# Mixture-of-experts stages: the activation written back into its PSUM bank, and the activated rows split from there

**Trace summary.** One profiled execution on the slowest core, in us unless ns is written; L12 is line 12 of the kernel. 1 busy time (PEld: TensorE's weight loads), 2 busy tenths in 40 slices (PEclk: granted clock), 3 DMA queues, 4 the chain that ended last, 5 costly groups with the idle time before them and its releaser, 6 DMA issues. The chain is left out here.

```text
span 2890.0 us, 40909 instructions
## 1 busy us (share of the span) xinstructions
PE 1990.3 (69%) x9952; PEld 1540.8 (53%) x9952; DVE 1639.2 (57%) x3587; ACT 920.0 (32%) x1995; POOL 1739.2 (60%) x1318
## 2 busy tenths in 40 slices
PE   0777776877777698298829866776666048888860
PEld 0566653444434387288717744444445048888860
DVE  7765553555555523266666656666665136666652
ACT  0222220000000034144433355555553034555430
POOL 0588883777777600666541277777772566666656
PEclk9977786677787797599959978888896579999985
DMA  7000002333333500455410033333332345555544
GB/s 296 13 2 2 2 2 92 105 104 105 105 105 105 92 0 0 161 191 193 161 44 19 24 103 108 108 108 108 109 108 31 106 153 197 203 195 191 191 139 118
DMA packets 129054, 303.34 MB, mean 105 GB/s; under 512 B 39469, under 2 KB 79104, under 8 KB 115845
## 3 DMA queue, kind: packets, MB, share of 16 engines
q0 software_dynamic: 65536, 130.82, 17.7%
q1 hardware_dynamic: 43840, 152.01, 14.7%
q10 hardware_dynamic: 19650, 20.21, 2.1%
HBM read 256.29 MB, written 46.27 MB: 105 GB/s over the span
## 5 line engine op out<-in xcount | busy, mean ns | idle before, releaser
L804 PE MATMUL p_part<-edge_rows,one_hot 128*125 128x256 f32 x1664 | 627.2, 493 | 300.0 <-DVE one_hot L692 123.8
L804 PEld LDWEIGHTS p_part<-edge_rows,one_hot 128*125 128x125 f32 x1664 | 324.8, 229 | 564.7 <-DVE one_hot L692 208.7
L636 POOL DMA_INDIRECT edge_rows<-xn_d,gather_idx x416 | 393.6, 946 | 164.6 <-issue 123.6
L636 POOL DMA_INDIRECT edge_rows<-xj_d,gather_idx x416 | 394.3, 948 | 136.5 <-issue 118.5
L1228 POOL TENSOR_TENSOR w_lo_e<-w_raw_early,w_hi_e 128x2048 fp32r<-128x2048 f32 x72 | 331.4, 4620 | 122.7 <-ACT w_hi_e L1190 122.7
L342 POOL DMA_INDIRECT edges_d<-scatter_rec,scatter_idx x200 | 288.9, 1445 | 147.4 <-issue 138.3
L1264 DVE CAST h_hi_e<-hidden_e 128x512 fp32r<-128x512 f32 x192 | 232.7, 1212 | 107.5 <-ACT hidden_e L1211 107.5
L739 DVE TENSOR_TENSOR node_sums<-node_sums,p_part 125x256 f32 x416 | 175.1, 421 | 196.2 <-PE p_part L804 193.4
L1281 PE MATMUL p_Y_e<-w_hi_e,h_hi_e 128*128 128x256 f32 x768 | 233.9, 305 | 67.3 <-DVE h_lo_e L1266 53.7
L531 PE MATMUL p_sorted<-hot_tile,hot_row 125*128 125x416 f32 x800 | 226.2, 444 | 76.6 <-ACT hot_tile L368 50.8
L1211 ACT ACTIVATE hidden_e<-p_H_e,bias_e 128x256 f32<-128x256 f32 x384 | 161.2, 471 | 340.8 <-DVE h_lo_e L1266 175.4
(11 more groups left out here) (304 smaller groups left out, 3896.2 us busy)
## 6 DMA issues: line engine op xcount, KB each, us to landing
w_raw_early<-in_f_w SPq DMA_DIRECT2D x78, 1024.0 KB, 5.0
w_raw_e<-in_f_w SPq DMA_DIRECT2D x24, 1024.0 KB, 4.9
rows_e<-rows_d SPq DMA_DIRECT2D x50, 256.0 KB, 2.7
rows_d<-zero_rows SPq DMA_DIRECT2D x24, 512.0 KB, 9.8
y_d<-out_rows_e ACTq DMA_DIRECT2D x48, 256.0 KB, 3.1
edge_rows<-xn_d,gather_idx POOLq DMA_INDIRECT x416, 2.7
edge_rows<-xj_d,gather_idx POOLq DMA_INDIRECT x416, 2.8
bias_e<-in_f_b SPq DMA_DIRECT2D x50, 132.0 KB, 2.3
```

The lines of the kernel that those rows point to most:

```text
L636: g.indirect_dma_start(out=rows[:, s, :], out_offset=None, in_=table, in_offset=bass.IndirectOffsetOnAxis(ap=idx[:, s // QT, s % QT:s % QT ...
L804: nc.tensor.matmul(part[s % 4][0:P, 0:D], hot[:, s, :], rows[:, s, 0:D], start=True, stop=True).then_inc(summed, 1)
```

**Old kernel.**

| what | value |
|---|---|
| time, median of 3 | 2890.81 us (2888.51 to 2893.5) |
| span of the profiled execution | 2890.0 us |
| TensorE busy | 1990.3 us (69%) |
| VectorE busy | 1639.2 us (57%) |
| GpSimd busy | 1739.2 us (60%) |
| ScalarE busy | 920.0 us (32%) |

**Computes.**

```python
# layer 0: capacity 489 rows for each expert, rows in buf[e]
hmid = jax.nn.relu(jnp.einsum('ecd,edf->ecf', buf, w1) + b1[:, None, :])
ybuf = jnp.einsum('ecf,efd->ecd', hmid, w2) + b2[:, None, :]
# layer 1: two experts for each of 3125 rows
h = jax.nn.gelu(xf @ W1[e] + b1[e], approximate=False)
out = out + w_dense[:, e:e + 1] * (h @ W2[e] + b2[e])
```

**Patch.** The two `hidden` buffers in SBUF go away. ScalarE writes the activated block over the block that it read, in the same PSUM bank. VectorE makes the high and low halves from the PSUM bank. The first product goes round three banks (HB = 3) instead of two, and a bank may be refilled only once it has been split, not as soon as it is activated. In `second`, the wait for the bank of the second product is now one for each block of 128 rows, and `turn` waits for the previous transposed rows to be split. The sizes in the diff keep their values: `rows_of` is 256 in both layers, `per_bank` 2, `steps` 4 and `TB` 1.

```diff
     chunks = (CHUNKS0, NCH)[layer]
-    nt, pairs = CH // 128, KF // 2
+    rows_of = (CH0, CH)[layer]
+    nt, per_bank = rows_of // 128, 512 // rows_of
+    steps = KF // per_bank
     act = (ACT.Relu, ACT.Gelu)[layer]
     buf, ybuf = k.buf[layer], k.ybuf[layer]
     aw, ab = a[f"f{layer}_w"], a[f"f{layer}_b"]
+    HB = 3
...
-        hid = [sb(f"hidden{q}", [128, 2, CH]) for q in range(2)]
-        h_hi, h_lo = sb("h_hi", [128, KF, CH], F32R), sb("h_lo", [128, KF, CH], F32R)
+        x_hi, x_lo = sb("x_hi", [128, KD, rows_of], F32R), sb("x_lo", [128, KD, rows_of], F32R)
+        h_hi, h_lo = sb("h_hi", [128, KF, rows_of], F32R), sb("h_lo", [128, KF, rows_of], F32R)
...
-        pT, pH, pY = ps("p_T"), [ps(f"p_H{i}") for i in range(2)], [ps(f"p_Y{i}") for i in range(nt)]
+        TB = KD * rows_of // 512
+        pT, pH, pY = [ps(f"p_T{i}") for i in range(TB)], [ps(f"p_H{i}") for i in range(HB)], [ps(f"p_Y{i}") for i in range(2)]
...
-                        for q in range(pairs):
-                            s.wait_ge(up, 1 + n * pairs + q + 1)
-
-                            s.wait_ge(h_split, 1 + n * pairs + max(q - 1, 0))
-                            for f in range(2):
-                                s.activation(hid[q % 2][:, f, :], pH[q % 2][:, f * CH:(f + 1) * CH], act,
-                                             bias=bias[h][:, 2 * q + f:2 * q + f + 1]).then_inc(acted, 1)
+                        for q in range(steps):
+                            s.wait_ge(up, 1 + n * steps + q + 1)
+                            for f in range(per_bank):
+                                cell = pH[q % HB][:, f * rows_of:(f + 1) * rows_of]
+                                at = per_bank * q + f
+                                s.activation(cell, cell, act, bias=bias[h][:, at:at + 1]).then_inc(acted, 1)
...
                 def split_x(n):
                     v.wait_ge(turned, 1 + n + 1)
-                    v.tensor_copy(x_hi[:, :, :], both).then_inc(x_high, 1)
-                    v.wait_ge(x_high, n + 1)
-                    v.tensor_tensor(x_lo[:, :, :], both, x_hi[:, :, :].bitcast(F32), ALU.subtract).then_inc(x_split, 1)
+                    for b in range(TB):
+                        half = slice(b * KD // TB, (b + 1) * KD // TB)
+                        both = pT[b][:, :].rearrange("p (i n) -> p i n", n=rows_of)
+                        v.tensor_copy(x_hi[:, half, :], both).then_inc(x_high, 1)
+                        v.wait_ge(x_high, n * TB + b + 1)
+                        v.tensor_tensor(x_lo[:, half, :], both, x_hi[:, half, :].bitcast(F32), ALU.subtract)\
+                            .then_inc(x_split, 1)
 
                 split_x(0)
                 with v.Fori(0, chunks // 2) as r:
                     for h in range(2):
                         n = r * 2 + h
-                        for q in range(pairs):
-                            pair = slice(2 * q, 2 * q + 2)
-                            v.wait_ge(acted, 1 + n * KF + 2 * q + 2)
-                            v.wait_ge(down, 1 + n * nt)
-                            v.tensor_copy(h_hi[:, pair, :], hid[q % 2][:, :, :]).then_inc(h_high, 1)
-                            v.wait_ge(h_high, n * pairs + q + 1)
-                            v.tensor_tensor(h_lo[:, pair, :], hid[q % 2][:, :, :], h_hi[:, pair, :].bitcast(F32),
-                                            ALU.subtract).then_inc(h_split, 1)
+                        v.wait_ge(down, 1 + n * nt)
+                        for q in range(steps):
+                            fs = slice(per_bank * q, per_bank * (q + 1))
+                            held = pH[q % HB][:, :].rearrange("p (f n) -> p f n", n=rows_of)
+                            v.wait_ge(acted, 1 + n * KF + per_bank * (q + 1))
+                            v.tensor_copy(h_hi[:, fs, :], held).then_inc(h_high, 1)
+                            v.wait_ge(h_high, n * steps + q + 1)
+                            v.tensor_tensor(h_lo[:, fs, :], held, h_hi[:, fs, :].bitcast(F32), ALU.subtract)\
+                                .then_inc(h_split, 1)
                         split_x(n + 1)
                         v.wait_ge(y_free[h], r + 1)
                         for t in range(nt):
                             v.wait_ge(down, 1 + n * nt + t + 1)
-                            v.tensor_tensor(y[h][:, t, :], pY[t][:, 0:D], bias[h][:, KF:KF + D], ALU.add)\
+                            v.tensor_tensor(y[h][:, t, :], pY[t % 2][:, 0:D], bias[h][:, KF:KF + D], ALU.add)\
...
-                def turn(h, loads):
+                def turn(n, h, loads):
                     pe.wait_ge(rows_in[h], loads * 16)
+                    pe.wait_ge(x_split, n * TB)
                     for i in range(KD):
                         for t in range(nt):
-                            last = nc.tensor.transpose(pT[:, i * CH + t * 128:i * CH + (t + 1) * 128],
+                            at = (i * rows_of + t * 128) % 512
+                            last = nc.tensor.transpose(pT[(i * rows_of + t * 128) // 512][:, at:at + 128],
                                                        rows[h][:, t, i * 128:(i + 1) * 128], k.ident[:, :])
                     last.then_inc(turned, 1)
 
                 def first(n, h):
                     pe.wait_ge(w_lo[0], 1 + n + 1)
-                    pe.wait_ge(x_split, n + 1)
-                    for q in range(pairs):
-                        pe.wait_ge(acted, 1 + n * KF + 2 * max(q - 1, 0))
-                        for f in range(2):
+                    pe.wait_ge(x_split, n * TB + TB)
+                    for q in range(steps):
+                        if q < HB:
+                            pe.wait_ge(h_split, 1 + n * steps)
+                        else:
+                            pe.wait_ge(h_split, 1 + n * steps + q - HB + 1)
+                        for f in range(per_bank):
                             for i in range(KD):
-                                at = i * FF + (2 * q + f) * 128
-                                last = product(pH[q % 2][:, f * CH:(f + 1) * CH],
+                                at = i * FF + (per_bank * q + f) * 128
+                                last = product(pH[q % HB][:, f * rows_of:(f + 1) * rows_of],
                                                (hi[0][h][:, at:at + 128], lo[0][h][:, at:at + 128]),
                                                (x_hi[:, i, :], x_lo[:, i, :]), i == 0, i == KD - 1)
                         last.then_inc(up, 1)
 
                 def second(n, h):
                     pe.wait_ge(w_lo[1], 1 + n + 1)
-                    pe.wait_ge(biased, 1 + n * nt)
                     for t in range(nt):
+                        pe.wait_ge(biased, 1 + n * nt + max(t - 1, 0))
                         for f in range(KF):
-                            if t == 0 and f % 2 == 0:
-                                pe.wait_ge(h_split, 1 + n * pairs + f // 2 + 1)
+                            if t == 0 and f % per_bank == 0:
+                                pe.wait_ge(h_split, 1 + n * steps + f // per_bank + 1)
                             at = slice(t * 128, (t + 1) * 128)
-                            last = product(pY[t][:, 0:D], (h_hi[:, f, at], h_lo[:, f, at]),
+                            last = product(pY[t % 2][:, 0:D], (h_hi[:, f, at], h_lo[:, f, at]),
                                            (hi[1][h][:, f * D:(f + 1) * D], lo[1][h][:, f * D:(f + 1) * D]),
                                            f == 0, f == KF - 1)
...
-                turn(0, 1)
+                turn(0, 0, 1)
                 with pe.Fori(0, chunks // 2) as r:
                     for h in range(2):
                         n = r * 2 + h
                         first(n, h)
-                        turn(1 - h, r + 1 + h)
+                        turn(n + 1, 1 - h, r + 1 + h)
                         second(n, h)
```

More of the change, by code:

```diff
@@ L37 @@
 ROW0 = -(-CAP0 // CH) * CH
-CHUNKS0 = X * ROW0 // CH
+CH0 = CH
+CHUNKS0 = X * ROW0 // CH0
 NCH = (2 * N + X * (CH - 1)) // CH
@@ L1136, in experts @@
         rows = [sb(f"rows{h}", [128, nt, D]) for h in range(2)]
-        x_hi, x_lo = sb("x_hi", [128, KD, CH], F32R), sb("x_lo", [128, KD, CH], F32R)
-        hid = [sb(f"hidden{q}", [128, 2, CH]) for q in range(2)]
-        h_hi, h_lo = sb("h_hi", [128, KF, CH], F32R), sb("h_lo", [128, KF, CH], F32R)
+        x_hi, x_lo = sb("x_hi", [128, KD, rows_of], F32R), sb("x_lo", [128, KD, rows_of], F32R)
+        h_hi, h_lo = sb("h_hi", [128, KF, rows_of], F32R), sb("h_lo", [128, KF, rows_of], F32R)
         y = [sb(f"out_rows{h}", [128, nt, D]) for h in range(2)]
         warm = sb("warm", [128, 1])
-        pT, pH, pY = ps("p_T"), [ps(f"p_H{i}") for i in range(2)], [ps(f"p_Y{i}") for i in range(nt)]
+        TB = KD * rows_of // 512
+        pT, pH, pY = [ps(f"p_T{i}") for i in range(TB)], [ps(f"p_H{i}") for i in range(HB)], [ps(f"p_Y{i}") for i in range(2)]
         w_in = k.w_in
@@ L1152, in load_rows @@
                 def load_rows(n, h):
```

(10 more changed lines are left out.)

**After the run.** Change in run time: -3.9%.

The changed kernel takes 2778.75 us (median of 4, 2769.87 to 2779.16) against 2890.43 us (median of 4, 2888.51 to 2893.5): 111.7 us less, ratio 0.9605, 95% interval 0.9591 to 0.962.

A forecast was written before the change was run, and what follows sets the result against it. The prediction took TensorE, whose second-product weight loads wait for the hidden rows' low halves, to bound the expert stages. Saving 2.1 us in each of 46 chunks gives 97 us, hence 2795 us, range 2775 to 2830.

The forecast's parts named there:

- The main cause: Expert stages: a chunk's first hidden-row cast, 3.84 us against 0.42, collides with GpSimd's subtractions; 3.4 us stall per chunk.
- SBUF access: Where VectorE's cast, reading and writing SBUF, was taken to collide with GpSimd; a cast from PSUM would never be stretched.
- TensorE's wait: Second product's weight loads wait for the hidden rows' low halves: 55.7 us in the 340 us window, 2.3 us per chunk.
- The sum: Forecast saving over both expert stages: 2.1 us in each of 46 chunks, 97 us.
- the chunk after the change: Forecast length of one expert-stage chunk in the changed kernel: 12.0 us.
- the prediction's 46 chunks: Chunks counted as gaining, of 48 in the expert stages; the last ones have no subtractions beside them.
- the chunk without TensorE's wait: Expert-stage chunk if TensorE never waited for the low halves: 11.8 us.
- wait for the last split half: Second product wants the last half at 8.05 us, ready at 8.2: 0.2 to 0.3 us of wait per chunk.
- 14.2 us for a chunk before: Chunk time in the second expert stage before the change: 24 chunks in a 340 us window.
- the 2.1 us that it used: Forecast saving per expert-stage chunk, multiplied by 46 chunks to give 97 us.
- The rival: Casts from PSUM stall beside GpSimd too, first product's fourth step held: 48 x 0.8 us more, about 2930 us; slower 0.03.
- The smaller risks: Weights landing 5 us after issue could hold back copies at a shorter period; TensorE's clock might fall; no size given.

**Why the prediction was right, and where its sum was off.**

**The main cause, as forecast: VectorE's pass from SBUF waited for GpSimd.** Before, the first cast of the hidden rows in a chunk took 3.8 to 4.0 us instead of 0.42 and ended 0.3 us after GpSimd's subtractions for the weights' low halves. From the PSUM bank the cast takes 0.69 us, also inside GpSimd's 4.6 us instruction, and none of the 192 took more. A chunk of layer 1 went from 14.06 to 11.67 us, and the two expert stages, 114.4 us shorter together, hold all of the 111.7 us gained. Three more kernels show that this is the cause. With GpSimd subtracting only 128 of the 2048 columns and the rest of the loop left alone, the old cast from SBUF ran at 427 ns in the mean and a chunk took 11.75 us, against 14.06 before and 11.67 with the change. With the three banks and the waits of the changed kernel, but the hidden rows in SBUF, the cast was stretched as before and the kernel took 2936.2 us against 2892.6. And with the cast replaced by a sum of the hidden rows in SBUF and a bank of zeros in PSUM, that pass was free at 0.68 us, the stretch (2.85 us) moved to the subtraction behind it, and the kernel took 2883.8 us against 2891.5.

**What collides is narrower than "SBUF access", the word that the prediction used.** Stretched were a one-source cast between SBUF tiles and passes with two SBUF operands (a maximum of a tile with itself in place of the cast: 3.74 us instead of 0.69, kernel 2924.7 us against 2892.6; and, in the kernel before, the first subtraction of each stage: 4.97 us instead of 0.69). Free were passes with one PSUM operand, whether the other one lay in SBUF or there was none. So PSUM as the source helps both passes of the split; it had to be both, since the subtraction reads the high half from SBUF as well. The Trainium skill names both kinds that were stretched in "GPSIMD Engine Reference", section "1. Specifications": GpSimd's SBUF interfaces are shared with VectorE, with contention for "DVE instructions in a 2-port perf mode or with two SBUF inputs". The runs here agree, if the 0.42 us cast is taken for the first kind (3.8 to 4.0 us) and the maximum is the second (3.74 us). The Trainium skill's "VectorE: DVE Perf Modes", section "Why PSUM operands drop a tier", says that an operand in PSUM keeps an fp32 pass out of the fast two-port mode; the trace agrees with 0.69 us from PSUM against 0.42 from SBUF. The slower form was the better one.

**What the prediction left out: TensorE's wait was one side of a loop.** It took TensorE's wait for the low halves, 2.3 us a chunk, and subtracted it. That wait was real, but what fixed its length was a loop through GpSimd. GpSimd's subtractions (9.2 us) held back the cast; the split behind it held back the last activations; ScalarE's cast of the next weights came behind those; and GpSimd waited for that cast, 4.9 us in every chunk. Each step of ScalarE and GpSimd in it started within 0.1 us of the end of the one that it waited for. The change opens the loop, since no pass of VectorE waits for GpSimd any more: GpSimd is then idle for 2.4 us, ScalarE's activations wait for TensorE alone, and TensorE, busy in 70 of 70 us, sets the pace. That the gain came out near TensorE's wait is because, with the loop open, TensorE had no other wait. The loop also says what a smaller change costs: with the maximum in place of the cast its steps became 0.5 us longer, TensorE's wait grew from 2.3 to 2.9 us a chunk, the stages took 26 us more, and the kernel lost 32 us.

**The sum: 97 us forecast, 111.7 us measured.** One term was mis-sized, the chunk after the change: 12.0 us forecast, 11.7 measured. Over the prediction's 46 chunks these 0.3 us are 14 of the 15 us that it fell short. It had the chunk without TensorE's wait at 11.8 us and added 0.2 to 0.3 us of wait for the last split half; in two chunks of the new trace the gap there is 0.13 and 0.07 us. The activations into PSUM took 444 ns in the mean, not the 472 of those into SBUF, and the four pairs of passes came 1.32 to 1.42 us apart instead of 1.45. The count of 46 was right: in the last chunk of each layer, before the change, GpSimd had no subtraction left and no cast was stretched. The prediction's 14.2 us for a chunk before was 340 / 24; the stage gives 14.06, which fits the 2.1 us that it used better than the 14.2 does.

**The rival did not happen.** It was that casts from PSUM stall beside GpSimd too; they stay at 0.69 us. The smaller risks, a clock that falls in the denser stage and weights that land too late, did not either: the granted clock stayed 1.00 with TensorE busy in 70 of 70 us, and the weights' landing never shows among the waits.

**The third bank is needed in the new place, but the stall is the cause.** With PSUM as the place and only two banks the kernel took 2844.3 us: TensorE waited 1.3 us a chunk for a bank that must now stay filled until it is split. That is 48 of 112 us gained; the third bank brings the rest. With the hidden rows in SBUF the same three banks and waits gained nothing (2936.2 us). The old two banks were enough once GpSimd had little to do (11.75 us a chunk, TensorE busy in 50 of 50 us). Three banks in SBUF with the old, earlier release of a bank were not run.

**What to carry to other kernels.**

When one instance of a VectorE pass is many times longer than its siblings, look at what GpSimd is doing and whether both end together; then give that pass an operand in PSUM, even if it is slower by itself (0.69 us against 0.42 here). Check every pass of the group: with a PSUM operand for the first pass alone, the wait only moved to the second (2883.8 us against 2891.5 before; 2778.75 with both). Before pricing a wait, follow it round, step by step: if each step starts when the one in front of it ends and the chain comes back to the engine where it began, the period is a loop, and what counts is whether the change opens it. That busy and idle time of an engine sum to the period is no sign of it; they always do.

A buffer moved into PSUM is held for longer; count the banks again (two: 2844.3 us, three: 2778.75 us).

**What the runs showed of the hardware that was not expected.**

- A VectorE pass with two SBUF operands waits for GpSimd just as the fast cast does: 3.74 us instead of 0.69 for a maximum, up to 4.97 for the subtraction. It ended 0.5 us after GpSimd, the cast 0.3 us after it.
- The wait is for the GpSimd instruction that runs, and it goes both ways. With the subtractions cut in four, single passes took 0.9 to 1.67 us, and two of GpSimd's quarters beside them 1.50 and 1.73 us instead of 1.3. Cutting gained nothing (2899.9 us against 2891.5).
- An activation of 128x256 written back into its PSUM bank took 444 ns, into SBUF 472.
- With three banks and the hidden rows in SBUF, TensorE stood still inside the first products, for 2.5 us in the mean and 3.0 at most. After two pauses of 3.0 us its granted clock fell to 0.50, the lower of its two levels, about 1 us after work went on; after one of 2.2 us it stayed at 1.00. Over 50 us stretches it was 0.90 to 0.97. In the kernel before, whose longest pause was 1.3 us, and in the change, which doesn't pause, it was 1.00.
